# Attention loop of a fused Mamba-2 block, MLP and FFN: three pieces of work in another order

## The edit

Four moves, nothing added or taken away. In iteration 2 the first transposes of the second norm, `h2_t(0)`, with their ScalarE and VectorE halves, go behind the in-projection tiles 9 and 10, and ScalarE empties tile 8 ahead of rounding `y`. The up product of MLP step 0 goes ahead of the last chunk's `mix(7)`. The first step exponential goes from behind the fourth in-projection tile of the first half to behind the second.

```diff
+            def gate_up(c, j):
+                pe.wait_ge(plo, c + U0 + 1)
+                pe.wait_ge(h2t_lo, CPH)
+                if c == 0 and j == 0:
+                    pe.wait_ge(in_free, NHALF * IN_COUNT)
+                    pe.wait_ge(h2t_lo, CPH + 1)
+                elif c == 0:
+                    pe.wait_ge(bx_rdy, NCH)
+                else:
+                    pe.wait_ge((silu_rdy, gated_rdy)[j], c)
+                ...
@@ TensorE, chunk loop
                 if it == 0:
                     dt_t(1)
+                if it == NCH - 1:
+                    gate_up(0, 1)
                 mix(it)
                 fill(it, 1)
                 if it >= 1:
                     out_proj(it - 1)
                 fill(it, 2)
+                fill(it, 3)
+                fill(it, 4)
                 if it >= 2:
                     h2_t(it - 2)
-                fill(it, 3)
-                fill(it, 4)
                 if it + 2 < NCH:
                     bx_t(it + 2)
@@ TensorE, behind the loop
-            pe.wait_ge(h2t_lo, CPH)
-            gate_up(0)
+            gate_up(0, 0)
             h2_t(NCH - 2)
             out_proj(NCH - 1)
-            gate_up(1)
+            gate_up(1, 0)
+            gate_up(1, 1)
             h2_t(NCH - 1)
@@ ScalarE
                 leave(0, i)
-                if i == 3:
+                if i == 1:
                     dt_exps(0)
...
-                y_hi(it)
-                leave_between(it, 2)
+                if it == 2:
+                    leave_between(it, 2)
+                    y_hi(it)
+                else:
+                    y_hi(it)
+                    leave_between(it, 2)
                 if it >= 1:
                     square_hid(it - 1)
+                leave_between(it, 3)
+                leave_between(it, 4)
                 if it >= 2:
                     h2_hi(it - 2)
-                leave_between(it, 3)
-                leave_between(it, 4)
@@ VectorE
                 tiles_rest(it, 2)
+                tiles_rest(it, 3)
+                tiles_rest(it, 4)
                 if it >= 2:
                     h2_lo(it - 2)
-                tiles_rest(it, 3)
-                tiles_rest(it, 4)
```

More of the change, by code:

```diff
@@ L649, in h2_t @@
                 transpose_chunk(h2_bank(n), normed[:, n % 2, :], h2t_ps)
+            def gate_up(c, j):
[8 more added lines that the diff above has]
+                    pe.wait_ge((silu_rdy, gated_rdy)[j], c)
+                for k in range(KT):
+                    last = three(B_IN[j][:, :], pair_hi[:, c % 2, j, k, :], pair_lo[:, c % 2, j, k, :],
+                                 act_hi[:, 0, k, :], act_lo[:, 0, k, :], k == 0, k == KT - 1)
+                last.then_inc((gate_ps, up_ps)[j], 1)
             def fill(it, place):
@@ L801, in ln_t @@
                 transpose_chunk(B_NT, resid[:, half * CPH + LN_ORDER[i], :], lt_ps)
-            pe.wait_ge(h2t_lo, CPH)
-            gate_up(0)
+            gate_up(0, 0)
             h2_t(NCH - 2)
             out_proj(NCH - 1)
-            gate_up(1)
+            gate_up(1, 0)
+            gate_up(1, 1)
             h2_t(NCH - 1)
             down_step(0)
[L810 to L813, removed]
+            for c in range(2, STEPS):
+                gate_up(c, 0)
+                gate_up(c, 1)
+                down_step(c - 1)
             for u in range(PLAIN, UNITS):
```

## What the kernel has to compute

```python
h   = rmsnorm(x) * ln1
z, xBC, dt = split(h @ w_in.T)                 # 512, 768, 4 columns
xBC = silu(causal_conv4(xBC) + conv_b)         # xs, B (128 each), C (4 heads x 128)
dt  = softplus(dt + dt_bias);  a = -exp(A_log) * dt
# chunks of 128 tokens, a state of 128x128 for each head runs over the chunks
att = (C @ B.T) * exp(cumsum differences of a), lower triangle
Y   = att @ (xs*dt) + C @ state * exp(cumsum a) + D*xs
h   = x + (Y * silu(z)) @ w_out.T
h2  = rmsnorm(h) * ln2
m   = h + (silu(h2 @ gate.T) * (h2 @ up.T)) @ down.T     # 1792 features
x   = layernorm(x + m)
x   = layernorm(x + swiglu_ffn(x))                       # 1376 features
```

## Baseline

| what | us |
|---|---|
| median of 3 runs | 558.29 (557.32 to 558.57) |
| profiled execution, its own time | 558.21 |
| its span | 556.5 |
| TensorE busy | 530.8 (95%) |
| VectorE / ScalarE / GpSimd busy | 446.8 / 332.8 / 125.1 |
| input of the first step exponential ready on VectorE (L1281) | 22.96 |
| in-projection tiles 9 and 10 of the second half on TensorE | 103.41 to 110.56 |
| last up product of step 0 ends (behind it stands `h2_t(6)`) | about 156.1 |

### One profiled run, no edit

One profiled execution on the slowest core, in us unless ns is written; L12 is line 12 of the kernel. 1 busy time (PEld: TensorE's weight loads), 2 busy tenths in 40 slices (PEclk: granted clock), 3 DMA queues, 4 the chain that ended last, 5 costly groups with the idle time before them and its releaser, 6 DMA issues.

```text
span 556.5 us, 8848 instructions
## 1 busy us (share of the span) xinstructions
PE 530.8 (95%) x3280; PEld 468.0 (84%) x3280; DVE 446.8 (80%) x629; ACT 332.8 (60%) x522; POOL 125.1 (22%) x199
## 2 busy tenths in 40 slices
PE   5998999799899999999999999999999999999993
PEld 4886777677688899999999999999999989899982
DVE  3796697677777898977997989879978998988855
ACT  4678656665475566555558576545576565575642
POOL 5579677156420000000032000000400000140003
PEclk7898999899999999999999999999999999999997
DMA  7421321110030333333322223333332124322602
GB/s 256 137 81 55 117 75 39 57 58 1 16 137 0 115 114 114 114 114 114 113 93 99 51 102 113 115 115 114 114 108 82 48 95 161 113 78 96 207 2 75
DMA packets 13723, 53.02 MB, mean 95 GB/s; under 512 B 2160, under 2 KB 2160, under 8 KB 10608
## 3 DMA queue, kind: packets, MB, share of 16 engines
q1 hardware_dynamic: 13680, 52.46, 27.3%
HBM read 50.35 MB, written 2.10 MB: 94 GB/s over the span
## 4 chain that ended last, share of the span: by engine, by line
PE 83%; POOL 7%; DVE 5%; issue 2%; ACT 1%; DMA 1%; SPq 0%; POOLq 0%; DVEq 0%; ACTq 0%
PE bank L517 25%; PE bank L519 25%; PE bank L518 25%; POOL dv L420 1%; PE bank L524 1%; POOL dv L414 1%; PE bank L609 1%; PE bank L623 1%; DVE xbc L1268 1%; PE bank L619 1%; POOL dv L421 1%; DMA resid<-in_x 1%; PE bank L605 1%; PE bank L599 1%; PE bank L629 1%
## 5 line engine op out<-in xcount | busy, mean ns | idle before, releaser
L468 POOL TENSOR_SCALAR rstd<-mv 128x1 f32<-128x1 f32 x16 | 6.2, 390 | 357.9 <-DVE mv L1561 356.8
L517 PE MATMUL bank<-t_hi,pair_hi 128*128 128x256 f32 x276 | 78.1, 283 | 1.9 <-issue 0.9
L517 PE MATMUL bank<-act_hi,pair_hi 128*128 128x512 f32 (+1 forms) x216 | 79.1, 366 | 0.2 <-DVE act_lo L1257 0.2
L519 PE MATMUL bank<-t_hi,pair_lo 128*128 128x256 f32 x276 | 77.0, 279 | 0.0
L518 PE MATMUL bank<-t_lo,pair_hi 128*128 128x256 f32 x276 | 76.8, 278 | 0.0
L517 PE MATMUL bank<-down_hi,g_hl 128*128 128x512 f32 x196 | 76.7, 391 | 0.1
L519 PE MATMUL bank<-down_hi,g_hl 128*128 128x512 f32 x196 | 76.7, 391 | 0.0
L518 PE MATMUL bank<-down_lo,g_hl 128*128 128x512 f32 x196 | 76.6, 391 | 0.0
L518 PE MATMUL bank<-act_lo,pair_hi 128*128 128x512 f32 (+1 forms) x216 | 75.1, 348 | 0.0
L519 PE MATMUL bank<-act_hi,pair_lo 128*128 128x512 f32 (+1 forms) x216 | 74.8, 346 | 0.0
L999 ACT ACTIVATE down_hi<-down_raw 128x1024 fp32r<-128x1024 f32 (+1 forms) x23 | 24.0, 1042 | 71.3 <-PE bank L519 71.3
(11 more groups left out here) (185 smaller groups left out, 1359.9 us busy)
## 6 DMA issues: line engine op xcount, KB each, us to landing
raw<-in_units SPq DMA_DIRECT2D x24, 1024.0 KB, 4.8
down_raw<-in_downs SPq DMA_DIRECT2D x22, 512.0 KB, 3.3
pair_raw<-in_pairs SPq DMA_DIRECT2D x16, 512.0 KB, 3.3
resid<-in_x SPq DMA_DIRECT2D x8, 256.0 KB, 6.1
down_raw<-in_firsts_w SPq DMA_DIRECT2D x8, 256.0 KB, 3.6
out<-resid SPq DMA_DIRECT2D x8, 256.0 KB, 3.3
ln_b<-in_ln SPq DMA_DIRECT2D x2, 256.0 KB, 4.8
down_raw<-in_downs SPq DMA_DIRECT2D x1, 256.0 KB, 2.8
```

The source lines that it names most:

```text
L468: pool.tensor_scalar(rstd[:, t:t + 1], mv[:, t, 1:2], EPS, None, ALU.add)\
L517: pe.matmul(dst, w_hi, m_hi, start=start, stop=False, skip_group_check=shared)
L519: return pe.matmul(dst, w_lo, m_hi, start=False, stop=stop, skip_group_check=shared)
```

## On the chip

Change in run time: -0.46%.

The changed kernel takes 555.54 us (median of 5 runs, 555.16 to 556.08), the kernel before 558.29 (median of 5 runs, 557.32 to 558.57): a ratio of 0.9954, 95% interval 0.9940 to 0.9967, so about 2.6 us less. The forecast was 553.4 us, between 550.8 and 557.0. The profiled execution after took 556.08 us, the slowest of its five runs, with a span of 554.4 us, 2.1 us under the span before.

The account below looks back on a forecast made before the run. The prediction took TensorE to bound the kernel, busy for 530.8 of 556.5 us, so only its gaps and the clock lost behind them could be won. Its terms, 4.1 + 0.8 + 0 = 4.9 us, gave 553.4 us, between 550.8 and 557.0.

Parts of the forecast that it names:

- The first term: First gap, scores waiting for GpSimd's softplus chain: all 2.40 us goes, plus about 1.7 us of slow TensorE; about 4.1 us.
- The second term: Second gap, 3.27 us: tile 9 fills it, TensorE stops again some 2.7 us before tile 10; 0.8 us won.
- The third term: Third gap, 2.54 us, at the last chunk's mix: filled, but comes back at the seventh norm's transposes; 0 us won.
- The sum: Whole kernel: 4.1 + 0.8 + 0 = 4.9 us won, so 553.4 us.
- The sentence that most could be lost if the new stops cost TensorE's clock: At the new stops: most of the 4.9 us could be lost if they cost TensorE's clock; no separate size given.

## Afterwards

### Why the forecast held in its range, and where its terms failed

**The main cause.** The gain comes from the earlier step exponential. The direction was right for the reason that the forecast gave; the size was about half of the 4.9 us forecast. With that move alone the kernel took 555.57 us against 558.62, a ratio of 0.9948; the whole change has 0.9954. The trace shows it in one stretch, from the first transposes of the steps to the second transposes of B and x: 36.09 us before, 33.24 in the changed kernel, 33.26 with the exponential alone. GpSimd's softplus chain started 7 us earlier, and the stop of 2.40 us that TensorE had for its triangle, with the slow products behind it, is gone.

**The first term was mis-sized: 4.1 us forecast, 2.85 measured.** The forecast said that the work up to the second stop hangs on TensorE or on what it releases, so that all of the stop and all of the slow stretch would be won. The step that failed is that it moved GpSimd's work and did not ask what VectorE does at its new place. From 42.46 us on the triangle and two weight remainders ran on GpSimd beside the last three convolution taps on VectorE; the taps took 5.79 us instead of 2.32, and the triangle 2.71 instead of 1.90. So the last tile of the first norm came late (a new wait of 0.89 us), and with the last tap ScalarE's rounding and copies (about 0.3 us more); these two make up nearly all of the missing 1.3 us. With the exponential one tile later the taps were back at 2.32 us and this stretch was another 1.45 us shorter, 4.30 us less than before; but there GpSimd came 0.66 us too late for the next scores, that next stretch took 1.37 us more, and the kernel stayed at a ratio of 0.9951. The full 4.1 us was there to be had in the first stretch, not behind it.

The Trainium skill's page SBUF — State Buffer, section "Who interferes with whom", states that a VectorE instruction with two inputs in SBUF contends with a GpSimd instruction that reads SBUF, by a pair of ports that is locked for one of the two. The taps have two such inputs, and the trace agrees that they contend (2.32 against 5.79 us); that the triangle too ran longer (2.71 against 1.90 us) shows that the cost fell on both engines. The ports themselves no run here shows.

**The second term held in mechanism, but was mis-sized: 0.8 us taken, none measured beyond the scatter.** The forecast said that tile 9 fills the stop at the second norm's first transposes, that tile 10 then waits for VectorE's weight remainder, and that little is left if the clock falls again; 0.8 us lay between that and the 1.9 us of a clock that stays. The clock fell: TensorE stopped 2.36 us ahead of tile 10, the granted clock was 0.50 behind it, and tile 10 took 4.44 instead of 2.73 us; the stretch took 21.67 us against 21.84, and 21.98 in the kernel with the tiles moved but the up product put back. That kernel, which has the exponential and the tiles moved, was not faster than the one with the exponential alone (0.9957 against 0.9948). With ten products that nobody reads in that stop the clock stayed at 1.00 and the stretch took 20.14 us, 1.70 under the kernel before: the stop itself is VectorE's, and the half clock was worth 1.53 us.

**The third term held: no gain.** The forecast said that the up product fills the stop ahead of the last chunk's mix, and that the stop comes back at the seventh norm's transposes, because VectorE's norm does not come earlier. It came back with 2.62 us, for the norm, as said. In the profiled execution the clock fell behind it, and 10.27 us were spent where 8.77 were before. That is not a cost of the new place alone: with the product put back, the clock fell behind the old stop of 2.54 us instead, and the kernel took 556.21 us against 558.62, a ratio of 0.9957, not to be told from the changed kernel. Which of these stops drops the clock differs from trace to trace. With one trace for each kernel it cannot be told whether it belongs to the kernel or to the execution, and what decides it stays open.

**The sum.** 2.85 us from the exponential, and nothing certain from the tiles and the up product. The two profiled spans differ by 2.1 us: 0.65 from the untouched start, 2.85 in the exponential's stretch and 0.2 in the tiles', and 1.5 lost behind the stop at the seventh norm. The sentence that most could be lost if the new stops cost TensorE's clock described what partly happened. The time that had been forecast, 553.4 us, was reached only by the kernel that keeps TensorE busy ahead of tile 10: 553.28 us, by an edit that the forecast did not contain.

### What to carry to other kernels

When work on one engine is moved earlier, look up what the neighbour that reads the same memory does at the new time, as well as who waits for the work: here 3.5 us of slower taps cost a third of what the stretch could give. A product moved into a stop ahead of one wait only helps if the next wait on that engine also moves; if another engine's chain ends it, the stop comes back there. And the stops of TensorE here, 2.4 to 3.6 us long, had two prices, their own length and, behind most of them, 1.3 to 2.7 us of half clock; in the two stops where it was tried, products that nobody reads saved the second without touching the first.

### What the runs showed of the hardware

TensorE's clock behind stops of nearly the same length was not the same. Granted clock in a stretch behind each stop:

| stop of TensorE | idle us, kernel | behind it |
|---|---|---|
| first scores | 2.40, before | 0.56 (52 to 54 us) |
| norm transposes, `it` 2 | 3.27, before; 3.33, exponential alone; 3.57, exponential one tile later | 0.50; 0.50; 0.50 |
| tile 10 | 2.36, changed; 2.38, changed but for the up product; 2.36, changed, with eleven products in the stop at the norm | 0.50; 0.50; 0.50 |
| last chunk's mix | 2.54, before; 2.56, exponential alone | 1.00; 1.00 |
| last chunk's mix | 2.54, changed but for the up product; 2.56, exponential one tile later | 0.50; 0.50 |
| seventh norm | 2.62, changed | 0.50 |
| seventh norm | 2.62, changed, with ten products that nobody reads ahead of tile 10 | 1.00 |

With 2.62 us of idle time and the same products behind it, one trace lost 1.5 us and the other nothing, so the length of a stop alone does not tell. Eleven products of 512 columns in the stop at the norm, or ten at tile 10, kept the clock at 1.00 (products 0.23 us apart instead of 0.43).

At the kernel's start the clock rose at another moment in each of the seven traces: of the first 24 in-projection products, of 256 columns each, 9 to 23 ran at 0.21 us apart and the rest at 0.12, and with that the first transposes of the steps came at 20.64 to 22.21 us. The Trainium skill's page TensorE: Matmul & The Clock Gate, section "What's actually happening", calls the number of slow products at a kernel's start run-variable; these traces agree. Of stops inside a kernel that sentence says nothing.
